# A transformer attention block with latent tokens: another order of the work on three engines

## What was changed

On TensorE the score groups go in pairs (1 and 0, 3 and 2, 5 and 4), `max_t` stands behind `scores(0)` and `lat_scores`, `project_v` ahead of `scores(3)`, and the order of `sum_v` is 0, 1, 2, 3 instead of 1, 3, 2, 0; the constant for the last sum follows it. On ScalarE `lat_oT` comes ahead of `shift`, `remote` ahead of the second pair of exponentials, and in that pair group 3 comes first. On VectorE `copy_v` comes ahead of `norm1`, the maxima go 1, 0, 3, 2, 5, 4 with the last by the middle of the slot, `shift2` stands directly behind `scale2`, and the latent reciprocal and norm come later, ahead of `gate_dif`.

```diff
-LAST_ST, LAST_PV, LAST_MAX = 6, 0, 4
+LAST_ST, LAST_PV, LAST_MAX = 6, 3, 4
@@ ScalarE, slot
                 if T:
+                    lat_oT(m)
                     shift(m)
-                    lat_oT(m)
                 if S:
                     lat_exp(t)
...
                 if A:
                     modulated(a)
                 if T:
+                    remote(m)
+                    exps(m, 3)
                     exps(m, 2)
-                    exps(m, 3)
                 if C:
                     gate_tanh(c)
                 if T:
-                    remote(m)
                     exps(m, 5)
@@ TensorE, slot
                 if S:
                     scores(t, 1)
-                if T:
-                    max_t(m)
-                if S:
                     scores(t, 0)
                     lat_scores(t)
                 if T:
+                    max_t(m)
                     lat_out_t(m)
+                if K:
+                    project_v(k)
                 if S:
                     scores(t, 3)
-                if K:
-                    project_v(k)
-                if T:
-                    scores_t(m, 1)
+                    scores(t, 2)
                 if C:
                     out_tokens(c)
                 if T:
+                    scores_t(m, 1)
                     scores_t(m, 0)
-                if S:
-                    scores(t, 2)
+                    lat_remote(m)
                 if A:
                     ln_t(a)
                 if T:
-                    lat_remote(m)
+                    scores_t(m, 3)
+                    scores_t(m, 2)
                 if S:
                     scores(t, 5)
-                if T:
-                    scores_t(m, 3)
-                    scores_t(m, 2)
+                    scores(t, 4)
                 if K:
                     project_lat(k)
...
                 if S:
                     lat_p_t(t)
-                    scores(t, 4)
                 if C:
                     mixed_t(c)
                 if T:
-                    sum_v(m, 1)
+                    sum_v(m, 0)
                 if C:
                     project_out(c)
                 if T:
+                    sum_v(m, 1)
+                    sum_v(m, 2)
                     sum_v(m, 3)
-                    sum_v(m, 2)
-                    sum_v(m, 0)
@@ VectorE, slot
                     maxima(t, 0)
+                if K:
+                    copy_v(k)
                 if A:
                     norm1(a)
                 if S:
                     maxima(t, 3)
-                if K:
-                    copy_v(k)
+                    maxima(t, 2)
                 if C:
                     prob_sum(c)
...
                 if C:
                     local_out(c)
-                if S:
-                    lat_recip(t)
                 if D:
                     scale2(d)
+                    shift2(d)
                 if S:
                     maxima(t, 5)
-                    maxima(t, 2)
-                if D:
-                    shift2(d)
-                if S:
-                    lat_norm(t)
+                    maxima(t, 4)
                 if D:
                     bn3(d)
...
                 if K:
                     copy_rk(k)
-                if C:
-                    gate_dif(c)
-                if K:
                     copy_rv(k)
                 if D:
                     add_eps3(d)
+                if S:
+                    lat_recip(t)
+                    lat_norm(t)
                 if C:
+                    gate_dif(c)
                     mix_heads(c)
...
-                if S:
-                    maxima(t, 4)
                 if D:
                     finish(d)
```

## What the kernel has to compute

```python
# x: (4, 1024, 256); 16 heads of 16; window of 128 keys; 64 latent tokens of 16 tokens each
h = layernorm(x) * (1 + ca) + sa
q, k, v = split(h @ qkv_w + qkv_b)
scores = where(0 < dist <= 128, q @ k.T / 4, NEG)          # local attention, per head
local = softmax(scores) @ v
pooled = mean of 16 tokens of h;  rk, rv = pooled @ rkv_w + rkv_b;  rq = h @ rq_w + rq_b
lat_out = softmax(where(earlier chunks, rq @ rk.T / 4, NEG)) @ rv
remote = lat_out @ rout_w + rout_b
gate = sigmoid(local @ gl_w + remote @ gr_w)
x = x + ga * ((gate * local + (1 - gate) * remote) @ out_w + out_b)
h = layernorm(x) * (1 + cb) + sb
x = x + gb * (layernorm(h) * ln_g + ln_b)   # experts take cap = 4 // 16 = 0 tokens, so they add nothing
```

## Where the time went without the edit

| what | value |
|---|---|
| time, median of 3 | 575.29 us (574.83 to 580.44) |
| the profiled execution: its own time | 574.33 us |
| its span | 572.6 us |
| mean granted TensorE clock | 0.946 |
| TensorE matmul busy | 487.8 us (85%) |
| VectorE busy | 436.1 us (76%) |
| GpSimd busy | 379.1 us (66%) |
| ScalarE busy | 348.5 us (61%) |
| chain that ended last, TensorE's share | 64% |

### Profiler output for the unedited kernel

One profiled execution on the slowest core, in us unless ns is written; L12 is line 12 of the kernel. 1 busy time (PEld: TensorE's weight loads), 2 busy tenths in 40 slices (PEclk: granted clock), 3 DMA queues, 4 the chain that ended last, 5 costly groups with the idle time before them and its releaser, 6 DMA issues.

```text
span 572.6 us, 19855 instructions
## 1 busy us (share of the span) xinstructions
PE 487.8 (85%) x7168; PEld 367.4 (64%) x7168; DVE 436.1 (76%) x1193; ACT 348.5 (61%) x868; POOL 379.1 (66%) x516
## 2 busy tenths in 40 slices
PE   2535879899799989999999899999999899988661
PEld 2304557677577767777777677677777677766441
DVE  2156645988589978888889888888899688877554
ACT  1211465677577756677677667777777676666530
POOL 2222345777578758877788688777787587756663
PEclk9977889999899989999999999999999899989875
DMA  9558743707444453426171717171625344440000
GB/s 277 116 138 249 172 99 63 160 30 190 71 94 94 95 93 76 95 67 110 49 137 39 151 38 144 37 148 39 134 56 118 69 99 90 94 67 10 11 10 19
DMA packets 56523, 55.15 MB, mean 96 GB/s; under 512 B 7380, under 2 KB 53100, under 8 KB 54892
## 3 DMA queue, kind: packets, MB, share of 16 engines
q1 hardware_dynamic: 53564, 52.57, 41.4%
q10 hardware_dynamic: 2864, 1.31, 1.1%
HBM read 37.07 MB, written 16.80 MB: 94 GB/s over the span
## 4 chain that ended last, share of the span: by engine, by line
PE 64%; issue 13%; POOL 9%; DVE 6%; ACT 4%; DMA 2%; ACTq 1%; SPq 1%; POOLq 0%; DVEq 0%
PE p_pv L818 8%; PE p_qkv L730 8%; PE p_qkv L740 6%; PE p_misc L884 5%; PE p_y L805 4%; PE p_x L785 4%; PE p_y L806 4%; PE p_x L778 4%; PE p_a L751 3%; POOL pr L441 2%; PE p_a L830 2%; PE p_misc L867 2%; PE p_qkv L858 2%; PE p_a L716 2%; POOL pr L445 2%
## 5 line engine op out<-in xcount | busy, mean ns | idle before, releaser
L592 ACT ACTIVATE pr<-p_y 128x512 f32<-128x512 f32 x224 | 122.5, 595 | 56.7 <-PE p_y L806 55.9
L1158 DVE TENSOR_REDUCE mtok<-p_x 128x3 bf16<-128x480 f32 (+1 forms) x192 | 109.3, 585 | 30.5 <-PE p_x L785 28.8
L441 POOL TENSOR_SCALAR_AFFINE_SELECT pr<-pr 128x512 f32<-128x512 f32 x128 | 89.5, 700 | 10.7 <-ACT pr L594 6.8
L451 POOL TENSOR_TENSOR rstd<-ve,half 128x1 f32<-128x1 f32 x96 | 58.3, 607 | 47.9 <-DVE ve L1078 47.7
L469 POOL TENSOR_TENSOR dif<-local,rem 128x272 f32<-128x272 f32 x32 | 30.9, 966 | 81.7 <-DVE local L1196 81.7
L445 POOL TENSOR_SCALAR_AFFINE_SELECT pr<-pr 128x512 f32<-128x512 f32 x112 | 81.9, 732 | 0.0
L806 PE MATMUL p_y<-qst,kst 112*128 112x128 bf16 x512 | 73.1, 220 | 1.0 <-ACT qst L583 1.0
L805 PE MATMUL p_y<-qst,kst 112*128 112x128 bf16 x448 | 67.1, 222 | 7.4 <-ACT pr L592 4.8
L818 PE MATMUL p_pv<-pr,vp 128*18 128x128 f32 x1920 | 67.5, 281 | 2.4 <-issue 1.1
L730 PE MATMUL p_qkv<-hT,wqk 128*128 128x256 f32 x256 | 66.1, 403 | 2.2 <-DVE qkf L1110 1.3
L583 ACT ACTIVATE qst<-p_pv 16x2048 bf16<-16x2048 bf16 x32 | 59.8, 1870 | 10.1 <-PE p_pv L794 9.6
(11 more groups left out here) (131 smaller groups left out, 1099.6 us busy)
## 6 DMA issues: line engine op xcount, KB each, us to landing
scr_q<-terms SPq DMA_DIRECT2D x16, 384.0 KB, 2.6
qst<-scr_q SPq DMA_DIRECT2D x16, 384.0 KB, 4.7
scr_k<-terms SPq DMA_DIRECT2D x16, 384.0 KB, 4.4
kst<-scr_k SPq DMA_DIRECT2D x16, 384.0 KB, 5.4
qst<-scr_q SPq DMA_DIRECT2D x16, 256.0 KB, 5.4
kst<-scr_k SPq DMA_DIRECT2D x16, 256.0 KB, 6.4
out_y<-y SPq DMA_DIRECT2D x32, 128.0 KB, 1.9
x_all<-in_x SPq DMA_DIRECT2D x3, 1024.0 KB, 8.3
```

The costliest lines, as they stand in the source:

```text
L441: ins = pool.affine_select(out=own, in_=own, compare_op=ALU.is_ge, fill=0.0, base=-1, pattern=[[0, 4], [1, P]], channel_multiplier=-1)
L592: act.activation(pr[:, 2 * i:2 * i + 2, :, :], src, ACT.Exp).then_inc(exp_done[i], 1)
L1158: dve.tensor_reduce(mtok[:, t % 2, KS + h0:KS + h1], p_x[i % 2][:, 0:(h1 - h0) * w].rearrange("p (h n) -> p h n", n=w), AX_X, ALU.max, neg ...
```

## On the chip

The edit cost 1.2% of the run time.

The changed kernel takes 581.75 us (median of 20 runs, 579.05 to 587.45); the kernel before takes 575.33 us (20 runs, 570.83 to 580.44). The ratio is 1.012, with a 95% interval of 1.0097 to 1.0143: the change is 1.2% slower. It moves the way that was forecast, but a third as far (1.2% against 3.1%). A ratio is formed from the runs near the fastest of each kernel, so it can differ from the quotient of the medians, by about 1% in the experiments of four runs each.

What follows compares the result with a forecast made beforehand. The prediction held TensorE to bound each slot of 14.4 to 15.6 us; the oT gain cancels, late mix costs 0.8 to 1.0 us, partly absorbed, leaving 0.6 us over 30 slots: 575.3 + 18 = 593 us, range 572 to 607.

Steps and rivals of the forecast that it cites:

- shift2 directly behind scale2 makes VectorE idle, and mix 1.5 us late: VectorE: idle about 1.4 us instead of 0.4 awaiting GpSimd's rstd2; mix ends at 12.2 us into the slot, not 10.7.
- local_out comes 0.5 us later: VectorE: local_out, ahead of GpSimd's difference and rstd2, comes 0.5 us later because it stands behind maxima(2).
- The 0.5 us wait for oT goes, but as much new waiting ahead of scores_t cancels it: TensorE: about 0.8 us of work ahead of max_t removes the 0.5 us wait; later shift and exponentials cancel that gain.
- the wait for the banks: TensorE ahead of scores_t(3) and (2): 0.5 us of new waiting for banks that the later exponentials free.
- Half of the slots already wait up to 1 us for keys: TensorE: half of the slots already wait up to 1 us for keys, which absorbs part of the 0.8 to 1.0 us.
- 0.6 us over 30 slots, 18 us: Whole kernel: net loss of 0.6 us in each of 30 slots, adding 18 us to 575.3 us.

## Review

### Why the direction was right and the size was not

**The main cause.** The change makes VectorE's `mix` late, and TensorE, which keeps the order of its list, then stands idle ahead of `mixed_t`: 13.7 us in 25 slots. With `sum_v(0)` and `sum_v(1)`, which were ready, put ahead of `mixed_t` and `project_out`, and nothing else altered, the changed kernel fell from 581.75 to 576.87 us, the time of the kernel before (ratio 1.0003, interval 0.9972 to 1.0033, where it had been 1.012). With the two waits that made `mix` late cut short, one for GpSimd and one for a score group, it fell to 572.36 us (ratio 0.9933, interval 0.99 to 0.9966).

**"shift2 directly behind scale2 makes VectorE idle, and mix 1.5 us late": right in effect, incomplete in cause.** The idle time was forecast as 1.4 us and measured as 1.16; `mix` came 1.3 us later in the slot (12.6 against 11.3 us), TensorE's new wait was 0.71 us in the middle slots, where 0.8 to 1.0 was forecast (times into a slot are counted from its first score group, at 388.5 us before and 379.1 us in the changed kernel). But GpSimd's `rstd2` was only one of two things that VectorE lacked. With `shift2` moved back behind the maxima alone, the wait did not go: VectorE waited 0.85 us for `scores(5)` instead, and the kernel took 587.8 us. `scores(5)` had been put behind `scores_t(3)` and `scores_t(2)`, which wait for banks that ScalarE's exponentials free. Both inputs come 7.3 to 7.7 us into this slot of the changed kernel (386.39 - 379.1 = 7.3 us for the end of `scores(5)`, 386.77 - 379.1 = 7.7 us for the start of `shift2`), so removing one uncovers the other. With both moved `mix` came earlier, by 0.6 us; `scores(5)` and `scores(4)` moved alone were not run. The Trainium skill, page "PSUM — Partial Sum Buffer", section "Engine vs sequencer instructions", calls the queues of ScalarE, VectorE and GpSimd strict first-in, first-out; the trace agrees: in the changed kernel VectorE stood still for 1.16 us ahead of `shift2`, though `scores(5)`, the input of the next maxima in its list, had ended 0.38 us before `shift2` began (386.39 against 386.77 us).

**"local_out comes 0.5 us later": too much.** It ends 6.1 us into the slot in the changed kernel and 5.9 us before (385.21 - 379.1 and 394.37 - 388.5). Of the 1.3 us, 0.2 us come from here; 0.8 us are VectorE's longer wait (1.16 against 0.37 us), and about 0.2 us more is in the two instructions of the mix, of which the last section tells.

**"The 0.5 us wait for oT goes, but as much new waiting ahead of scores_t cancels it": the outcome holds.** With `max_t` moved alone behind `scores(0)` and `lat_scores` in the kernel before, the wait for `oT` went from 10.9 us to nothing, and the kernel did not gain (ratio 1.004, interval 0.9981 to 1.0098). Half of it went back to two other waits, 2.3 us more at the first score group, where the stacked keys seem to be late, and 3.1 us ahead of `scores_t`, for `shift`; for the other half no run gives one place. In a quiet slot of the changed kernel TensorE takes 2.7 us from the start of `lat_remote` to that of `project_lat` (383.78 to 386.52) for the same kind of work that takes about 1.8 us when nothing waits (0.5 us `lat_remote`, 0.3 us `ln_t`, 0.5 us two groups of `scores_t`, 0.5 us two of `scores`), so some 0.9 us was lost there, where 0.5 us was forecast for the wait for the banks alone.

**"Half of the slots already wait up to 1 us for keys": misread.** The figure behind it, 6.5 us in 16 waits between 280 and 420 us, is that of TensorE's weight loads (PEld). The matmuls themselves waited there twice (total us, times, longest):

```profile
PE p_x L778 <- issue: 2.1, 2, 1.2
```

Over the whole kernel the matmuls' wait there fell by 2.7 us, from 11.1 to 8.4 us, so the keys absorbed little.

**"0.6 us over 30 slots, 18 us": this term failed.** Measured were 6.4 us between the medians, and 6.0 us between the profiled executions (578.6 - 572.6). The loss per slot was near the forecast, the number of slots that show it was not. By the starts of `max_t`, the 15 slots from about 225 to 449 us of the kernel before lost 9.9 us together, 0.66 us each. The first ten lost 0.6 us together, the last six gained 1.3 us, and the beginning and the drain behind the last `max_t` gained 0.8 and 2.4 us: 9.9 + 0.6 - 1.3 - 0.8 - 2.4 = 6.0. Where nothing was lost, the changed kernel had the higher granted clock. Windows (stretch: us, busy of PE, PEld, DVE, ACT and POOL with counts, granted clock, DMA share, GB/s) of the first ten and the last six slots, the kernel before:

```profile
66.46:225.67 159.21, 144.37 (x2209) 110.23 (x2209) 124.00 (x341) 106.47 (x270) 109.47 (x146) 0.96 0.46 100
448.72:541.06 92.34, 83.95 (x1347) 62.28 (x1343) 72.37 (x187) 59.94 (x148) 64.32 (x88) 0.94 0.29 62
```

The changed kernel:

```profile
65.67:225.43 159.76, 140.75 (x2210) 107.27 (x2208) 122.13 (x341) 105.93 (x270) 108.04 (x146) 0.98 0.47 101
458.41:549.46 91.05, 79.80 (x1327) 59.12 (x1324) 71.28 (x187) 59.44 (x148) 63.36 (x88) 0.98 0.31 63
```

In the 15 slots between them the clock was 1.00 in both kernels, and there the loss stands in full; in the drain the clock was 0.68 before and 0.75 in the changed kernel. It is not one execution alone: the mean granted clock of the changed kernel's 20 runs is 0.953, and that of the kernel before is 0.944 over 13 runs and 0.941 over 19. So what the sum left out are slots in which the kernel before was itself disturbed and the changed one was less so. Two slots of the kernel before, a disturbed one and one that is undisturbed:

```profile
209.20:225.70 16.50, 15.82 (x245) 12.13 (x241) 12.92 (x37) 10.65 (x27) 11.40 (x16) 0.90 0.20 57
404.60:419.70 15.10, 14.69 (x232) 11.23 (x232) 13.40 (x37) 11.13 (x28) 12.10 (x17) 1.00 0.70 135
```

Two more are like the first, from 448.7 us (16.2 us at 0.89) and from 494.3 us (16.2 us at 0.89). In the slots from 209.2 and from 448.7 us, TensorE had just waited ahead of the first score group, 1.85 and 1.95 us, and then ran a while at its lower level:

```profile
208.77 0.27 PE L778 MATMUL p_x<-edge,ident_bf 128*32 128x192 bf16 x4 [1.85 <-issue]
```

The changed kernel has 14.9, 14.7 and 15.0 us for the slots of the same number. A slot that is longer for another reason gives the loads of the keys more time, which fits the fall of that wait from 11.1 to 8.4 us. That the clock gave back the difference is argued from these rows and means; no run of its own tested it, and why the changed kernel has fewer drops stays open.

### What to carry to other kernels

When an in-order engine is late with a result, list everything that it waits for ahead of it, and when each arrives. Two inputs that arrive together can hide each other: here, moving one alone left the wait at 12.4 us of 13.7, and moving both took it to 6.4 us. Keep ready work in the list of the engine that waits, directly ahead of the step that depends on another engine's late result; here two sums of 0.6 us, moved, were worth the whole loss of 1.2%. Don't take an idle total for time to be won: 14.8 us of idle time went with that move, and the median fell by 4.9 us. A per-slot loss is not to be multiplied by all slots: look first for slots in which the matmuls (not only the weight loads) already wait for something else, or which run at a lower clock.

### What was not expected of the hardware

In the kernel before, a wait of 1.85 us of TensorE was followed by a granted clock of 0.66, on average, in the 5 us from 210 us on, though TensorE was busy all the time in them; the 5 us around the wait itself still show 1.00. Windows of the kernel before, same columns as above:

```profile
205.00:210.00 5.00, 3.15 (x63) 2.18 (x64) 3.02 (x9) 2.31 (x5) 3.17 (x4) 1.00 0.73 101
210.00:215.00 5.00, 5.00 (x53) 3.78 (x53) 2.96 (x10) 3.69 (x12) 1.05 (x2) 0.66 0.23 79
```

A mean of 0.66 is a mix of the two levels, 1.2 and 2.4 GHz; the slots behind the waits of 1.85 and 1.95 us took 16.5 and 16.2 us against 15.1, so the waits cost a further 1.1 to 1.4 us (an estimate from these slots). It did not come behind every such wait: with `max_t` alone moved later, a wait of 3.06 us that ended at 149.78 us was followed by 7.5 us at 1.00, and in the changed kernel with the two sums moved, so was one of 2.53 us. The Trainium skill, page "TensorE: Matmul & The Clock Gate", Part 1, has a monitor set the clock by how busy TensorE has been recently; the trace agrees in that the clock falls behind the wait and not in it.

The same instruction, the first half of the mix (`mix<-th,dif`), took 0.40 us in the kernel before and 0.85 us in the changed one (medians of its 32: 0.41 and 0.85 us). In the changed kernel it starts at 390.37 us, inside an instruction of GpSimd that lasts until 390.94 us, and ends 0.28 us after that:

```profile
390.12 0.82 POOL L445 TENSOR_SCALAR_AFFINE_SELECT pr<-pr 128x512 f32<-128x512 f32 x1
```

In the kernel before it started at 398.59 us, 0.11 us before the end of such an instruction, and took 0.40 us. The 0.45 us more are part of the 1.3 us by which `mix` is late, but the second half of the mix took 0.23 us less in that slot (0.42 against 0.65 us), so that both together cost about 0.2 us. The Trainium skill, page "SBUF — State Buffer", section "SBUF: two separate sides", has VectorE with two inputs from that memory and a reading GpSimd lock each other out of a shared pair of ports; the two rows agree with it, and no run here isolates it.
